# Cross-attention and expert layers on eight cores: the prologue's zero fills split and moved, fewer dummy products, another order of keys and query writes

## The chip, the cores and the metric

The kernel runs as one program on the 8 cores of one Trainium2 chip. Each core computes its own 256 of the 2,048 rows of the output. The metric is the device time of the slowest core in microseconds (us). The cores exchange nothing.

## The reference, cut to what matters

Two layers, each a cross-attention and a mixture of experts, added to the residual x (4 batches, 512 rows, 128 columns); the context has 154 rows of 96 columns for each batch.

```python
x = x + L0_xattn(layernorm(x), ctx)   # 16 heads of 8: softmax(q k^T / sqrt 8) v, then Wo
x = x + L0_ffn(layernorm(x))          # 8 experts, top 1, each expert takes its first 256 rows only
x = x + L1_xattn(layernorm(x), ctx)   # 8 heads of 64
x = x + L1_ffn(layernorm(x))          # 16 experts of width 64, top 4 within 2 of 4 groups, and a shared one
```

The limit of 256 rows for each expert counts rows over all four batches. So every core computes the first attention and the router for all 2,048 rows, and the rest for its own 256 rows.

## The kernel before

**Engines and order.** The program writes one instruction stream for each engine by hand: SP issues most transfers, GpSimd (POOL) does fills and scales rows, VectorE (DVE) does statistics, low parts and maxima, ScalarE (ACT) does copies out of PSUM and the exponentials, TensorE (PE) does products. They meet only at semaphores. The first attention runs as 8 jobs (batch and half of the head groups), each with 10 score tiles; time is counted in beats, one score tile a beat, from FIRST_BEAT = -18. Tables such as MAX_AT, VALUES_AT, TURN_AT and STATS_AT say at which beat a step stands in each engine's stream. Beats below 0 are the maxima of jobs 0 and 1, the values of three batches and the queries of batch 1. Beat 5 is the first that needs the stacked queries of batch 1 (job 2): TensorE waits there for `q_st2`.

**The prologue.** Batch 0 goes a direct way. VectorE copies the key weights three times into wk3 (L1162), TensorE multiplies them with the context (L640), ScalarE writes the high part kh (L439), VectorE the low part (L1168) and with it the direct keys into kst (L1175). In parallel VectorE takes the statistics of x (`stats`, L1136 to L1141), GpSimd the power -1/2 (`rows_scale`, L385), VectorE scales batch 0 into xn (L1148), TensorE turns it (L663), ScalarE copies it into lnT0 (L465), and four direct query products follow (L701), whose high parts go to qh (L451) and low parts to qst (L1184).

**Keys of batches 1 to 3.** One product of two instructions (L645) into PSUM bank 5, a high part (L443) and a low part (L1178) in kp, three transfers to k_parts in device memory (L318), and four back into kst, stacked by head (`stack_keys`, L340). The queries of batches 1 to 3 take the same way through q_parts: `write_queries` (L324) sends the high part twice and the low part once, `stack_queries` (L331) brings them back. For batch 1 this stands in SP's stream behind the transfer of the negated maxima of job 0 (L354).

**Zero fills.** GpSimd fills the pads of the context, then all of `keys` (L377), wgc, wogc and k1 (L378 to L380), and before the scaling of batch 2 the late part of `asked` (L399). VectorE fills zeros, the early part of `asked` (L1157) and all of v0 (L1158). 

**Dummy products.** `stay_awake(bank, n)` issues n products of 512 columns on zeros (L633). AWAKE says how many stand where: 8 at the start ("loads"), 6 and 7 before the first turning ("rows" and "scale", the latter behind a wait for ve), 3 behind it ("turned").

Of the kernel before, what the change touches and what calls it, by code (L numbers as in the profile page):

```python
# [20 lines left out]
B = 4  # L21
# [53 lines left out]
STATS_AT = {2: 3}  # L75
# [5 lines left out]
DIRECT_BANK = (1, 5, 4, 0)  # L81
VALUES_BANK = (5, 4, 5, 0)
# [24 lines left out]
AWAKE = {"loads": 8, "rows": 6, "scale": 7, "turned": 3, "first": 1, "rows1": 2, "raw": 1, "weighed": 1,  # L107
# [51 lines left out]
def build(nc, x, xT, ctxT, w_kv, w_first, w_kv1, w_late, be, cf, cb, kones, out):  # L159
# [3 lines left out]
    with es:  # L163
        def sb(name, shape, dt=F32):
# [27 lines left out]
        lowq, lowk, head = (cfs[:, cf_at[n]] for n in ("lowq", "lowk", "head"))  # L192
        cf_first, wf_first = cf_at["center"].start, wf_at["wo"].start
# [90 lines left out]
            "zeros kst_zero qst_zero qst_zero_late v0_zero k1_zero ctx_pad pads ln_xnp "  # L284
# [19 lines left out]
        def _(sp):  # L304
# [3 lines left out]
            for b in range(1, B):  # L308
# [4 lines left out]
            sp.dma_start(kst[KR:KM], kones.bitcast(F16).unsqueeze(1).broadcast_to([GH, B * NG0, CW]))\  # L313
                .then_inc(s["kones_st"], 16)

# [23 lines left out]
            def stack_keys(a):  # L339
                sp.dma_start(kst[HR * a:HR * a + HR, NG0:, a * NK:(a + 1) * NK],  # L340
                             kd[a].rearrange("t (d g) (b k) -> (t d) (g b) k", g=NG0, b=B - 1)).then_inc(s["k_st"], 16)

            sp.wait_ge(s["k_wr"], 16 * len(KPART))
            for a in range(GH):
                stack_keys(a)
            for k in range(JOBS):

# [9 lines left out]
                if k < B - 1:  # L357
                    load_queries(k + 1)
# [14 lines left out]
        def _(pool):  # L373
            g = nc.gpsimd
            g.memset(ctx_wide[:, :, 0:PAD_L], 0.0)
            g.memset(ctx_wide[:, :, PAD_L + NK:], 0.0).then_inc(s["ctx_pad"], 1)
            g.memset(keys[:].bitcast(U32), 0).then_inc(s["kst_zero"], 1)  # L377
            g.memset(wgc[:], 0.0)  # L378
            g.memset(wogc[:], 0.0)
            g.memset(k1[:], 0.0).then_inc(s["k1_zero"], 1)  # L380
# [15 lines left out]
            rows_scale(0)  # L396
            rows_scaled(1)
            pool.wait_ge(s["ln_xnp"], QT)
            g.memset(asked[KR:, NG0 * NQ // 2:].bitcast(U32), 0).then_inc(s["qst_zero_late"], 1)  # L399
            pool.wait_ge(s["qst_zero_late"], 1)  # L400
            rows_scaled(2)
# [25 lines left out]
        def _(act):  # L427
# [13 lines left out]
            a.activation(minus[:], ident, ACT.Copy, scale=-1.0).then_inc(s["minus"], 1)  # L441
# [29 lines left out]
            def values_in(b):  # L471

                act.wait_ge(s["v0_ps"], b + 1)
                if b == 0:
                    act.wait_ge(s["v0_zero"], 1)
# [7 lines left out]
            for g in range(NG0):  # L483
                direct_high(g)
# [1056 lines left out]
```

## Time and profile before

| What | us |
|---|---|
| Three runs | 162.09, 162.25, 162.77 |
| Profiled execution | 163.14 |
| Its slowest span (core 6) | 161.3 |
| Spans of all cores | 157.0 to 161.3 |
| PE busy on core 6 | 146.9 (91%) |
| DVE, ACT, POOL busy on core 6 | 106.6, 86.2, 32.1 |

A span runs from a core's first to its last instruction; the time of the execution has some more around it. The busy shares are averages over the whole span. PE's share is lower in the first 40 us, where the engines wait for one another. The granted clock of TensorE is given for each core and each stretch; 1.00 is full speed and 0.50 is half. Some of the rows below are of core 2, whose span is among the shortest, and some of core 6, the slowest.

### The profile page before, as it was taken

To read this page: it belongs to the slowest core of one execution; us is meant where nothing else is said; L and a number is where in the kernel's file an instruction comes from. 1 tells how busy PE (TensorE), PEld (TensorE's weight loads), DVE (VectorE), ACT (ScalarE), POOL (GpSimd) and SP (SyncE) were. 2 spreads that over 40 slices of the span, in tenths; PEclk is the share of its full clock that TensorE was granted. 3 is DMA by queue.
4 is the path that set the end of the run, shared out by engine and by line. 5 is a ranking of instruction groups with operands and counts; after the bars stand their busy time and mean duration, and the time that the engine had idled before them with its cause. 6 is when DMAs were issued, how large, how long until landed. Compare 5 with 4: busy or idle time off the path is not lost.

```text
span 161.3 us, 2742 instructions; the slowest of 8 cores (157.0 to 161.3 us)
## 1 busy us (share of the span) xinstructions
PE 146.9 (91%) x955; PEld 83.0 (51%) x955; DVE 106.6 (66%) x300; ACT 86.2 (53%) x189; POOL 32.1 (20%) x39
## 2 busy tenths in 40 slices
PE   7399989996998988999979999899999999999992
PEld 2144379471434334343424462433379689987782
DVE  5994773578588568597876963264447677354882
ACT  3051930238466667676656747878512449514930
POOL 8724996001800057000100000000000120001000
PEclk9969975599999999999999999999999999999999
DMA  4852130024032937404022062000000000000001
GB/s 91 218 174 67 44 66 0 4 57 140 2 83 41 333 105 251 156 0 153 0 67 90 0 181 94 4 4 0 0 0 4 0 0 0 4 0 0 2 4 33
DMA packets 7549, 9.96 MB, mean 62 GB/s; under 512 B 2056, under 2 KB 6144, under 8 KB 7408
## 3 DMA queue, kind: packets, MB, share of 16 engines
q1 hardware_dynamic: 6976, 9.33, 19.3%
q10 hardware_dynamic: 560, 0.46, 1.1%
q8 instruction: 8, 0.13, 0.3%
q14 instruction: 5, 0.04, 0.1%
HBM read 8.06 MB, written 1.67 MB: 60 GB/s over the span
## 4 chain that ended last, share of the span: by engine, by line
PE 70%; DVE 13%; DMA 7%; ACT 4%; issue 3%; SPq 1%; DVEq 0%; ACTq 0%
PE banks L776 12%; PE banks L749 9%; PE banks L763 8%; PE banks L633 4%; PE banks L680 4%; DMA asked<-negm 4%; DVE mx L1195 3%; PE banks L1076 3%; PE banks L1011 3%; PE banks L985 3%; PE banks L1105 2%; PE banks L950 2%; DMA asked<-q_parts 2%; DVE v L1158 2%; PE banks L689 2%
## 5 line engine op out<-in xcount | busy, mean ns | idle before, releaser
L1195 DVE TENSOR_REDUCE mx<-banks 128x4 f32<-128x616 f32 x64 | 49.0, 804 | 20.3 <-PE banks L749 20.0
L502 ACT ACTIVATE pt<-banks 128x512 f32<-128x512 f32 x80 | 45.3, 594 | 19.1 <-PE banks L763 18.9
L763 PE MATMUL banks<-asked,keys 128*128 128x512 f16 x80 | 29.9, 383 | 1.0 <-ACT pt L502 0.4
L749 PE MATMUL banks<-keys,asked 128*128 128x308 f16 x128 | 28.7, 315 | 2.3 <-DMA asked<-q_parts 1.2
L776 PE MATMUL banks<-pt,v 128*32 128x512 f32 x192 | 25.6, 605 | 0.0
L749 PEld LDWEIGHTS banks<-keys,asked 128*128 128x128 f16 x128 | 12.5, 107 | 14.1 <-DVE mx L1195 4.0
L763 PEld LDWEIGHTS banks<-asked,keys 128*128 128x128 f16 x80 | 8.0, 102 | 20.8 <-ACT pt L502 14.7
L417 POOL TENSOR_TENSOR rstd<-ve,consts_f 128x2 f32<-128x2 f32 x3 | 2.2, 719 | 73.4 <-DVE ve L1141 57.2
L633 PE MATMUL banks<-zeros 128*128 128x512 bf16 x36 | 11.8, 479 | 1.2 <-DVE zeros L1156 1.2
L680 PEld LDWEIGHTS banks<-wkv,ctx_wide 112*128 112x128 f32 x64 | 9.7, 229 | 0.4
L393 POOL TENSOR_SCALAR xn<-xs,mv,rstd 128x128 f32<-128x128 f32 x12 | 9.4, 793 | 0.3
L680 PE MATMUL banks<-wkv,ctx_wide 112*128 112x36 f32 x64 | 9.3, 301 | 0.0
L537 ACT ACTIVATE oT<-banks 128x512 f32<-128x512 f32 x8 | 4.8, 597 | 8.1 <-PE banks L776 8.1
L414 POOL TENSOR_SCALAR xr<-xr,w_first_s 128x2048 f32<-128x2048 f32 x1 | 5.4, 5444 | 14.2 <-DMA xr<-xT 14.2
L385 POOL TENSOR_TENSOR rstd<-ve,consts_f 128x4 f32<-128x4 f32 x4 | 4.1, 1023 | 19.5 <-DVE ve L1141 19.5
L633 PEld LDWEIGHTS banks<-zeros 128*128 128x128 bf16 x36 | 4.2, 119 | 7.1 <-issue 4.1
L776 PEld LDWEIGHTS banks<-pt,v 128*32 128x32 f32 x192 | 3.8, 108 | 6.2 <-issue 3.8
L1295 DVE TENSOR_TENSOR mxr<-banks,lnT 128x256 f32<-128x256 f32 x8 | 3.3, 422 | 5.5 <-PE banks L833 5.2
L465 ACT ACTIVATE lnT<-banks 128x512 f32<-128x512 f32 x4 | 2.4, 597 | 5.5 <-PE banks L663 5.5
L479 ACT ACTIVATE v<-banks 128x144 f32<-128x144 f32 x8 | 1.9, 302 | 6.3 <-PE banks L680 6.3
L804 PE MATMUL banks<-consts_f,oT 128*128 128x128 f32 x32 | 4.9, 276 | 0.2 <-ACT oT L537 0.2
L950 PE MATMUL banks<-w_late_s,mxr 128*128 128x128 f32 x32 | 4.9, 288 | 0.0
(208 smaller groups left out, 225.1 us busy)
## 6 DMA issues: line engine op xcount, KB each, us to landing
w_late_s<-w_late SPq DMA_DIRECT2D x4, 596.0 KB, 4.2
q_parts<-qp SPq DMA_DIRECT2D x9, 128.0 KB, 2.4
asked<-q_parts SPq DMA_DIRECT2D x6, 192.0 KB, 3.3
xs<-x SPq DMA_DIRECT2D x4, 256.0 KB, 7.5
xr<-xT SPq DMA_DIRECT2D x1, 1024.0 KB, 8.0
consts_b<-const_b SPq DMA_DIRECT2D x1, 608.0 KB
wkv<-w_kv SPq DMA_DIRECT2D x1, 451.5 KB
k_parts<-kp SPq DMA_DIRECT2D x3, 115.5 KB
```

The costliest lines, as they stand in the source:

```text
L393: g.tensor_scalar(xn[:, b, i, :], xs[:, t, :], mv[:, t, 0:1], rstd[:, t:t + 1], ALU.subtract, ALU.mult).then_inc(s["ln_xnp"], 1)
L414: g.tensor_scalar(xr[:], xr[:], bo0c, None, ALU.add).then_inc(s["xr_bias"], 1)
L502: a.activation(pt0[:, t % PT, :], ps[SCORES[t % 2]], ACT.Exp, scale=SCALE0).then_inc(s["a_exp"], 1)
L633: mm(ps[bank], zeros[:, 0:P], zeros[:], start=True, stop=True)
L680: last = mm(ps[VALUES_BANK[b]][:, w * n:(w + 1) * n], ctx_wide[:, b, WINDOW_AT[w]:WINDOW_AT[w] + P], wv0[:, WINDOWS[w][1]], start=True, st ...
L749: last = mm(ps[MAXIMA[t % 2] + r][:, 0:2 * NK], qst[:, b, g, i * P:(i + 1) * P], kst[:, key_at(b, g), r * 2 * NK:(r + 1) * 2 * NK], start= ...
L763: mm(ps[SCORES[t % 2]], kst[:, key_at(b, g), j * P:(j + 1) * P], qst[:, b, g, :], start=True, stop=True).then_inc(s["a_s"], 1)
L776: last = mm(ps[VALUES][c:c + VW, :], v0[:, k // 2, 2 * (k % 2) + g, 2 * ENTRY[j, z]:2 * ENTRY[j, z] + 2] .rearrange("p a w -> p (a w)"), p ...
L804: last = transpose(ps[VALUES][:, q * P:(q + 1) * P], oT[:, k % 2, q * P:(q + 1) * P], ident)
L950: last = mm(ps[6 + q][:, 0:D], mxr[:, e, q * P:(q + 1) * P], weT[:, e, :], start=False, stop=(e == E0 - 1))
L985: last = mm(ps[MAXIMA[n % 2] + r][:, 0:2 * NK], rows1[:, i * P:(i + 1) * P], folded[:, 2 * g + r], start=True, stop=True)
L1195: v.reduce_max(mx[:, k % 2, :, m % 2, m // 2].rearrange("p (r a) -> p r a", r=2), banks[:, at:at + 2, 0:2 * NK].rearrange("p r (a k) -> p ...
```

## The change

VectorE fills only batch 0 of v0; GpSimd fills the rest later (semaphore `v0_zero_late`). GpSimd fills `keys` in three parts: batch 0's quarter first, the next 1,920 words behind wk3, the last 1,920 behind the direct keys (`kd_st`). The fills of wgc, wogc and k1 go behind that of `asked`. The transfer of ones into kst is split in two, the later one waiting for the third part.

The dummy products "scale" (7) and "turned" (3) go and "loads" falls from 8 to 6. The key product of batches 1 to 3 moves behind the first turning and into bank 7; TensorE no longer waits for `k0_lo` before the query products but before the first beat. ScalarE makes `minus` between the high parts 1 and 2 of the queries and the high part of the keys behind `turned(0)`. On VectorE the low part of the keys goes behind the statistics of batch 1, and the statistics of batch 2 go to beat -7. SP writes the high queries of batch 1 before it loads the negated maxima of job 0, and the low ones and the stacking behind it.

```diff
-STATS_AT = {2: 3}
+STATS_AT = {-7: 2, 2: 3}
+KEYS_BANK = 7
-AWAKE = {"loads": 8, "rows": 6, "scale": 7, "turned": 3, "first": 1, "rows1": 2, "raw": 1, "weighed": 1,
+AWAKE = {"loads": 6, "rows": 6, "first": 1, "rows1": 2, "raw": 1, "weighed": 1,
+        own_keys, half_keys = NG0 * CW // 2, (NG0 + B * NG0) * CW // 4
@@ sync
             sp.wait_ge(s["kst_zero"], 1)
-            sp.dma_start(kst[KR:KM], kones...[GH, B * NG0, CW])
+            sp.dma_start(kst[KR:KM, 0:NG0], kones...[GH, NG0, CW])
+            sp.wait_ge(s["kst_zero"], 3)
+            sp.dma_start(kst[KR:KM, NG0:], kones...[GH, (B - 1) * NG0, CW])   # kones_late
...
             for a in range(GH):
                 stack_keys(a)
+            write_queries(1, 0)
+            load_negated(0)
+            write_queries(1, 1)
+            stack_queries(1)
             for k in range(JOBS):
+                if k:
+                    load_negated(k)
-                if k < B - 1:
+                if 0 < k < B - 1:
                     load_queries(k + 1)
@@ gpsimd
+            g.memset(keys[:, 0:own_keys].bitcast(U32), 0).then_inc(s["kst_zero"], 1)
             g.memset(ctx_wide[:, :, 0:PAD_L], 0.0)
             g.memset(ctx_wide[:, :, PAD_L + NK:], 0.0).then_inc(s["ctx_pad"], 1)
-            g.memset(keys[:].bitcast(U32), 0).then_inc(s["kst_zero"], 1)
-            g.memset(wgc[:], 0.0); g.memset(wogc[:], 0.0); g.memset(k1[:], 0.0)
+            pool.wait_ge(s["wk3"], len(KPART))
+            g.memset(keys[:, own_keys:half_keys].bitcast(U32), 0).then_inc(s["kst_zero"], 1)
             rows_scale(0)
+            pool.wait_ge(s["kd_st"], GH)
+            g.memset(keys[:, half_keys:].bitcast(U32), 0).then_inc(s["kst_zero"], 1)
             rows_scaled(1)
+            g.memset(v0[:, 1:]...).then_inc(s["v0_zero_late"], 1)
             g.memset(asked[KR:, NG0 * NQ // 2:].bitcast(U32), 0).then_inc(s["qst_zero_late"], 1)
+            g.memset(wgc[:], 0.0); g.memset(wogc[:], 0.0); g.memset(k1[:], 0.0)
             rows_scaled(2)
@@ scalar
-            a.activation(minus[:], ident, ACT.Copy, scale=-1.0)
-            act.wait_ge(s["k0_ps"], 1)
-            a.activation(kp[:, 0, :], ps[5][:, 0:(B - 1) * NK], ACT.Copy)
             turned(0)
+            act.wait_ge(s["k0_ps"], 1)
+            a.activation(kp[:, 0, :], ps[KEYS_BANK][:, 0:(B - 1) * NK], ACT.Copy)
+            direct_high(0); direct_high(1)
+            a.activation(minus[:], ident, ACT.Copy, scale=-1.0)
+            direct_high(2); direct_high(3)
@@ tensor
-            pe.wait_ge(s["ld_ctx"], 16)
-            mm(ps[5][...], wkv[:, 0:D], ctx[:, 1:, :]).then_inc(s["k0_ps"], 1)
             stay_awake(0, AWAKE["rows"])
-            pe.wait_ge(s["ln_ve0"], 1)
-            stay_awake(0, AWAKE["scale"])
             pe.wait_ge(s["ld_cf0"], 16)
+            turn_in(0)
+            pe.wait_ge(s["ld_ctx"], 16)
+            mm(ps[KEYS_BANK][...], wkv[:, 0:D], ctx[:, 1:, :]).then_inc(s["k0_ps"], 1)
+            pe.wait_ge(s["ln_T0"], 1)
             pe.wait_ge(s["wq3"], len(QPART))
-            turn_in(0)
-            pe.wait_ge(s["k0_lo"], 1)
-            stay_awake(5, AWAKE["turned"])
-            pe.wait_ge(s["ln_T0"], 1)
             # four direct query products
...
             pe.wait_ge(s["kd_st"], GH)
+            pe.wait_ge(s["k0_lo"], 1)
@@ vector
-            v.memset(v0[:]...).then_inc(s["v0_zero"], 1)
+            v.memset(v0[:, 0]...).then_inc(s["v0_zero"], 1)
...
-            dve.wait_ge(s["k0_hi"], 1)
-            tt(kp[:, 1, :], ps[5][...], kp[:, 0, :], ALU.subtract).then_inc(s["k0_lo"], 1)
             stats(0, QT, QT, 1)
+            dve.wait_ge(s["k0_hi"], 1)
+            tt(kp[:, 1, :], ps[KEYS_BANK][...], kp[:, 0, :], ALU.subtract).then_inc(s["k0_lo"], 1)
             # low parts of the direct queries 0 and 1
-            dve.wait_ge(s["ld_x2"], 16)
-            stats(0, 2 * QT, QT, 2)
```

## Rows read from the trace of the kernel before

**Rows 1.** Spans and mean granted TensorE clock of the cores.

```profile
core 2: 157.2 us, clock 0.989
core 3: 161.0 us, clock 0.979
core 6: 161.3 us, clock 0.958
```

**Rows 2.** Chain of waits of core 6: start, duration, what.

```profile
9.85 4.08 PE banks L633 x13
...
35.20 2.38 DMA q_parts<-qp
```

**Rows 3.** Core 2, timeline and line L1162: start, us, engine, line, shapes [idle before <-releaser].

```profile
1.18 3.48 PE L633 MATMUL banks<-zeros 128*128 128x512 bf16 x8 [1.18 <-DVE zeros L1156]
3.00 2.62 DVE L1158 MEMSET v<- 128x3072 uint32 x1 [0.70 <-issue]
...
L1162 DVE COPY wk<-wkv x3: 253/1470/1481, 5.5 to 7.0; 112x128 f32<-112x128 f32 x3
...
5.82 1.12 POOL L380 MEMSET k<- 128x1232 f32 x1
7.41 1.94 PE L640 MATMUL banks<-ctx_wide,wk 112*96 112x154 f32 x8 [2.75 <-DVE wk L1162]
```

**Rows 4.** Core 6: issues of wkv and x (start, us), and their times to landing.

```profile
0.73 0.43 ACTq L429 DMA_DIRECT2D wkv<-w_kv  x1
1.19 0.41 SPq L306 DMA_DIRECT2D xs<-x  x1
...
wkv<-w_kv ACTq DMA_DIRECT2D x1, 119.0 KB, 3.0
DMA to landing us min/median/max: 4.7/7.5/7.9
```

**Rows 5.** Core 2, timeline from the first statistics to the direct queries.

```profile
7.18 0.86 DVE L1136 BATCH_NORM_STATS2 st<-xs 128x6 f32<-128x128 f32 x4
8.81 1.01 POOL L385 TENSOR_TENSOR rstd<-ve,consts_f 128x4 f32<-128x4 f32 x1 [1.87 <-DVE ve L1141]
9.14 1.75 PE L645 MATMUL banks<-ctx_wide,wkv 112*128 112x462 f32 x2
10.33 1.10 DVE L1148 TENSOR_SCALAR xn<-xs,mv,rstd 128x128 f32<-128x128 f32 x4
...
13.77 0.60 PE L663 MATMUL banks<-consts_f,xn 128*128 128x128 f32 x4
15.05 3.67 PE L701 MATMUL banks<-lnT,wq 128*96 128x512 f32 x8
```

**Rows 6.** Core 2, timeline at the second statistics and the third maximum.

```profile
18.91 2.65 POOL L399 MEMSET asked<- 32x3072 uint32 x1
19.83 1.76 DVE L1141 TENSOR_SCALAR ve<-mv 128x4 f32<-128x4 f32 x1
21.68 0.44 PE L749 MATMUL banks<-keys,asked 128*128 128x308 f16 x2 [0.79 <-DVE mx L1195]
```

**Rows 7.** Core 2, timeline: SP's transfers, TensorE at beat 5; then cores 3 and 6.

```profile
29.69 0.70 SPq L354 DMA_DIRECT2D asked<-negm  x1
30.44 1.88 SPq L324 DMA_DIRECT2D q_parts<-qp  x3
36.70 0.44 PE L749 MATMUL banks<-keys,asked 128*128 128x308 f16 x2 [1.25 <-DMA asked<-q_parts]
...
37.56 0.69 PE L749 MATMUL banks<-keys,asked 128*128 128x308 f16 x2 [1.72 <-DMA asked<-q_parts]
40.34 0.44 PE L749 MATMUL banks<-keys,asked 128*128 128x308 f16 x2 [1.18 <-DMA asked<-q_parts]
```

**Rows 8.** Core 6: clock tenths in 40 slices; core 3: engines' busy us, clock, DMA.

```profile
PEclk9969975599999999999999999999999999999999
...
36.00:40.00 4.00, 2.44 (x12) 1.47 (x13) 1.15 (x5) 1.65 (x5) 3.44 (x5) 0.61 0.24 79
```

More of the change, by code:

```diff
@@ L283, in build @@
             "kd_ps kd_hi kd_lo kd_st qd_ps qd_hi qd_lo "
-            "zeros kst_zero qst_zero qst_zero_late v0_zero k1_zero ctx_pad pads ln_xnp "
+            "zeros kst_zero qst_zero qst_zero_late v0_zero v0_zero_late kones_late k1_zero ctx_pad pads ln_xnp "
             "k0_ps k0_hi k0_lo k_wr k_st kones_st q0_ps q0_hi q0_lo q_wr "
@@ L337, in load_queries, with load_negated @@
                 stack_queries(b)
[L339 to L346, printed above, removed]
+            def load_negated(k):
                 b, h = k // 2, k % 2
@@ L355, in _, with stack_keys @@
                     .then_inc(s["a_ng_st"], 16)
-                if k < B - 1:
+            def stack_keys(a):
+                sp.dma_start(kst[HR * a:HR * a + HR, NG0:, a * NK:(a + 1) * NK],
+                             kd[a].rearrange("t (d g) (b k) -> (t d) (g b) k", g=NG0, b=B - 1)).then_inc(s["k_st"], 16)
+            sp.wait_ge(s["k_wr"], 16 * len(KPART))
+            for a in range(GH):
+                stack_keys(a)
+            write_queries(1, 0)
+            load_negated(0)
+            write_queries(1, 1)
+            stack_queries(1)
+            for k in range(JOBS):
+                if k:
+                    load_negated(k)
+                if 0 < k < B - 1:
                     load_queries(k + 1)
@@ L440, in _ @@
                              ACT.Copy, scale=lowk[0:KR]).then_inc(s["kd_hi"], 1)
-            a.activation(minus[:], ident, ACT.Copy, scale=-1.0).then_inc(s["minus"], 1)
-            act.wait_ge(s["k0_ps"], 1)
-            a.activation(kp[:, 0, :], ps[5][:, 0:(B - 1) * NK], ACT.Copy).then_inc(s["k0_hi"], 1)
             act.wait_ge(s["ld_wf0"], 16)
@@ L473, in values_in @@
                 act.wait_ge(s["v0_ps"], b + 1)
-                if b == 0:
-                    act.wait_ge(s["v0_zero"], 1)
+                act.wait_ge(s["v0_zero" if b == 0 else "v0_zero_late"], 1)
                 win = ps[VALUES_BANK[b]][:, 0:len(WINDOWS) * NG0 * VS]\
@@ L482, in _ @@
             turned(0)
-            for g in range(NG0):
-                direct_high(g)
+            act.wait_ge(s["k0_ps"], 1)
+            a.activation(kp[:, 0, :], ps[KEYS_BANK][:, 0:(B - 1) * NK], ACT.Copy).then_inc(s["k0_hi"], 1)
+            direct_high(0)
+            direct_high(1)
+            a.activation(minus[:], ident, ACT.Copy, scale=-1.0).then_inc(s["minus"], 1)
+            direct_high(2)
+            direct_high(3)
             def folded_in(p):
@@ L643, in _ @@
                     last.then_inc(s["kd_ps"], 1)
-            pe.wait_ge(s["ld_ctx"], 16)
-            mm(ps[5][:, 0:(B - 1) * NK].rearrange("p (b k) -> p b k", b=B - 1), wkv[:, 0:D], ctx[:, 1:, :],
-               start=True, stop=True).then_inc(s["k0_ps"], 1)
             def turn_in(b):
@@ L871, in _ @@
                             pe.wait_ge(s["k_st"], 16 * GH)
+                            pe.wait_ge(s["kones_late"], 16)
                             pe.wait_ge(s["qst_zero_late"], 1)
```

18 lines of the change are left out of this document (12 added, 6 removed).

## The prediction

> **What bounds the kernel now.** I began with the spans and clocks of the cores [rows 1]. Core 2 needs 157.2 us and core 6 needs 161.3 us for the same program, so two things add up to the time: a common course, and what the slowest core loses on top. The profiled execution took 163.14 us, 1.84 more than its slowest span; the median of the runs, 162.25, is 0.89 below it. By the same 1.84 a usual run has a slowest span of 160.4, 3.2 over core 2.
>
> The chain of waits [rows 2] tells that the stretch before the steady beats is a string of waits, with one odd link: 13 dummy products, 4.08 us, stand in the chain and set when the turned rows come out. The start of core 2 [rows 3] shows why the stretch begins late. VectorE fills v (2.62 us, to 5.62) before it copies wk. Of the three copies two take 1.47 and 1.48 us and one takes 0.25; the long ones end as GpSimd's fill of k ends (5.82 + 1.12 = 6.94). TensorE starts its first real product at 7.41, having waited 2.75. The weights had landed at 0.73 + 3.0 = 3.7 and the rows of x at 1.19 + 4.7 = 5.9 [rows 4].
>
> The same hold shows a second time [rows 6]: the small operation on ve takes 1.76 us and ends at 21.59, where GpSimd's fill of asked ends (18.91 + 2.65 = 21.56); TensorE then waits 0.79 for the maximum queued behind it. The last wait is at beat 5: TensorE stands 1.25 us for the stacked queries of batch 1 [rows 7]. From there the page has TensorE over 90% busy, and I take it that a microsecond won before beat 5 arrives at the end.
>
> **The change, part by part, on core 2.**
>
> *Zero fills.* v shrinks to a quarter: 0.66 us, from 3.00 to 3.66, so VectorE is ready when the weights are (3.73). GpSimd fills a quarter of the keys first (1280 words at v's 2.62 / 3072 us a word, 1.09 us) and the context pads, is done by 3, and then waits for wk3, so nothing of its own lies beside the copies. Three copies at 0.25 make 0.76; the other bound is the 1.7 from 5.54 to 7.26 that they take today [rows 3]. I take 0.8, because the copy that ran after the fill is the like case: wk3 at 4.6, first product at 4.7 and not 7.41. The statistics of batch 0 then wait for x: 5.9 and not 7.18, 1.3 earlier [rows 5]. The power on GpSimd ends at 8.6, and xn, which on this core also waited for keys' low part, comes at 8.6 to 9.7 and not 10.33 to 11.43.
>
> What the fills cost where they now stand: the second part of the keys (1920 words, 1.64) runs on GpSimd from 4.7 to 6.3, before ve is there; the third (1.64) from 11.1, when VectorE has written the direct keys, and can hold the small ve of batch 1 by 0.2 us. Fills of v (1.96), asked (2.65) and k (1.12, and two small ones) follow xn of batch 1, 17 to 23; the values of batch 1 are copied at beat -10 and the router's fold wants its zeros at beat -5, on this count about 22 and 26. VectorE has only maxima out of PSUM then. In the trace it ran those at their usual pace beside GpSimd's work; if not, each is held at most once, 1 to 2 us in all, and that end is in the range. SP now stands for the third part of the keys, and behind it are the transfers of k_parts and keys. It comes free at 12.7 and their source at 13.2, so it costs nothing until the keys are wanted at beat 5, ten microseconds after they land.
>
> *Dummy products and the order on TensorE.* Today 13 products end at 13.93 and the four turnings at 14.37 [rows 2, 5]. Afterwards six stand behind the direct keys: keys from 4.7 to 7.1 at worst, six products at 0.43 (3.48 us for eight in [rows 3]) to 9.7, then the turnings with xn (the last tile at 9.7), done at about 10.0. The key product of batches 1 to 3 comes next, now on the path, where it had been ahead of everything: 1.75 us at half clock, half of that at full. Beside it ScalarE copies lnT. First direct query product at 10.9 to 11.8; I take 11.5, against 15.05: **-3.5 us**. The cover that goes is the busy TensorE: the fillers ran in order to keep its clock, and without them the direct products (3.67 us at full clock) could take twice that.
>
> A copy to minus and the high part of the keys now stand among ScalarE's high parts of the queries. It is paced by TensorE there (3.67 / 4 = 0.92 a group), and the extra copy costs at most 0.3; I take 0.1, inside the rounding of the 3.5. The low part of the keys, which TensorE now waits for, is there at 13.2, before the last query product at 15.
>
> *Statistics of batch 2.* They leave VectorE ahead of the first maximum, and with them the held ve: **-0.8 us** at the third maximum [rows 6]. They return at beat -7: 0.86 for four bn_stats, and about 0.6 for the rest (from 8.04 to 8.81 in [rows 5]), 1.45 in all, between two maxima of job 1. Lower bound 0 (all of it in VectorE's waits for products), upper bound 1.45. I take half, 0.7, late at beat 5. GpSimd scales the rows of batch 2 after that, 4.2 us, and the turning of batch 2 at beat 5 has about 2 us left.
>
> *High queries first.* Today SP sends the maxima (0.70) and then three transfers of q_parts, 1.88 in all [rows 7], and the last one lands 2.4 us after its issue [rows 2]. The high part is made ahead of the low part, by one product and one copy, and its two transfers (0.63 each) now go ahead of the maxima, in time in which SP has nothing else; the third is 1.25 earlier, so the stacked queries land 1.25 earlier. TensorE was ready at 36.70 - 1.25 = 35.45 and is 0.7 later through the statistics. So the queries land in step with TensorE, and what is left is 1.25 - 0.7 = **-0.55 us**; the maxima's own transfer is late by 0 to 0.2 and has 1.5 to spare before score 0.
>
> Sum on core 2: 3.5 + 0.8 + 0.55 = 4.85, span 152.35.
>
> *What the slowest core adds.* Core 3 is 0.86 behind core 2 at beat 5 [rows 7] and 3.8 at the end [rows 1]. The rest, 2.9, follows its wait there: granted clock 0.61 in 36 to 40 us [rows 8], the half level (1.2 GHz) for most of it, with TensorE idle 1.72 us before it [rows 7]. Core 6 was near the half level over three slices of the page, 20 to 32 us (7, 5 and 5 tenths), and reached beat 5 at 40.34, 3.6 behind core 2. The wait that precedes the first kind all but goes; among eight cores with less filler I keep one such loss, 2.9. 152.35 + 2.9 + 1.84 = 157.1, say **157.2 us**.
>
> A rule speaks against the change. TensorE's own rows show it first: the cores fall to the half level after stretches in which TensorE waited. The Trainium skill, "TensorE: Matmul & The Clock Gate", section "HAM oscillation — how this bites in real kernels", says that waits between bursts of products bring the clock down again and again. By it, dropping 12 of the 24 dummies would lose what it wins; the third and fourth case below are that, priced from rows.
>
> **The rivals.**
> *No half-clock stretch on any core behind the start.* Half of the cores fell behind the beat 5 wait, as core 3 did [rows 7, 8]. Then the slowest is about 1 over core 2: 152.35 + 1 + 1.84 = 155.2. Against it: core 6 fell where no fillers were and no long wait either.
> *Direct queries at half clock.* Idle between 3.8 and 4.7, thin turnings at 9 to 10, and fewer fillers: if a core enters the queries at 1.2 GHz, 3.67 becomes 7.3 and ends the gain there: 157.2 + 3.67 = 160.9.
> *Slower.* The clock stays at the half level from the turning through the first maxima: key product +0.8, queries +3.7, and core 6's long stretch +3.6 on the same core: 157.2 + 8.1 = 165.3. It decides from the point where the loss exceeds 5.0. For it: core 6 has such a stretch in 20 to 32 us, without a long wait at its head [rows 8]. Against it: on core 6 the 13 products took 0.31 each, between the 0.43 of the half level and the 0.22 of the full one, so the clock came back under them, in good time for the queries, and after the change TensorE is busy without a gap from 4.7.
> *The change doesn't do what it says.* The copies are slow by themselves (1.7), or x lands late, and TensorE isn't ready before 12.5; with the statistics costing their 1.45: 3.5 becomes 2 and 0.55 becomes 0, 159.2 to 160.
>
> **How the numbers follow.** Forecast 0.52 (its own range 155.9 to 159), no stretch 0.18, half-clock queries 0.14, slower 0.08, not as said 0.08. The range 154.7 to 161.2 leaves out the slower case and the tail of the luckiest one. Within 0.5% (161.4 to 163.1), about what a measurement here can tell from no change, lies the upper end of the third and fifth case: 0.06. Slower 0.08, faster 0.86.
>
> **What would show it.** Right: wk copies 0.25 each at 3.7; first real product at 4.7; first direct query product by 12; no wait of TensorE on VectorE at the third maximum; at beat 5 a wait under 0.5 us, which ends with VectorE rather than with the transfer; core 2's like at 152 to 153. Wrong: 0.9 us between direct products of one group rather than 0.46; granted clock near 0.5 in 12 to 20; beat 5 later than 34 on an undisturbed core; reduce groups over 0.8 us mean beside GpSimd's fills.

## The result and the profile after

The changed kernel takes **155.97 us** (median of four runs, 155.56 to 156.56); the kernel before, beside it on the same chip, takes 162.51 (162.09 to 163.01). The ratio is 0.9605 with a 95% interval of 0.9572 to 0.9639: 6.4 us, or 4.0%, faster. A second measurement on another occasion gives 156.02 and 0.9604 (0.9566 to 0.9641). The forecast was 157.2, its range 154.7 to 161.2. Executions in which one die ran longer than the other at a lower clock, or whose time lay over 1.5% above the fastest of the same kernel, are left out of the times and ratios here; the experiment on the key product had no others and gets no ratio, and the trace of the fills alone is of such a one, so both are read core by core.

The first view is the list of cores of the changed kernel, with span and mean granted TensorE clock; it answers to [rows 1].

```profile
core 0: 153.2 us, clock 0.989
...
core 2: 152.7 us, clock 1.000
...
core 4: 152.9 us, clock 1.000
```

Core 2 went from 157.2 to 152.7, and the spread has shrunk: the slowest core is 0.5 over core 2, where it was 4.1 over it. This execution took 156.15, so 2.95 lie around the slowest span; it was 1.84 before.

The second view is core 2's timeline from the start to the third maximum (start, us, engine, line, operation, tiles, and in brackets the idle time before it with what ended it). It answers to [rows 3, 5, 6].

```profile
3.79 0.63 DVE L1178 COPY wk<-wkv 112x128 f32<-112x128 f32 x3 [0.57 <-DMA wkv<-w_kv]
4.58 2.34 PE L658 MATMUL banks<-ctx_wide,wk 112*96 112x154 f32 x8 [0.66 <-DVE wk L1178]
5.82 0.87 DVE L1152 BATCH_NORM_STATS2 st<-xs 128x6 f32<-128x128 f32 x4 [1.40 <-DMA xs<-x]
6.71 2.71 PE L651 MATMUL banks<-zeros 128*128 128x512 bf16 x6
8.59 1.11 DVE L1164 TENSOR_SCALAR xn<-xs,mv,rstd 128x128 f32<-128x128 f32 x4 [0.51 <-POOL rstd L395]
9.26 0.83 PE L678 MATMUL banks<-consts_f,xn 128*128 128x128 f32 x4
9.92 0.94 PE L710 MATMUL banks<-ctx_wide,wkv 112*128 112x462 f32 x2
10.77 3.67 PE L715 MATMUL banks<-lnT,wq 128*96 128x512 f32 x8
...
12.09 0.55 DVE L1157 TENSOR_SCALAR ve<-mv 128x4 f32<-128x4 f32 x1
...
16.45 0.43 PE L763 MATMUL banks<-keys,asked 128*128 128x308 f16 x2
```

VectorE's releasers have changed kind: its copies of wk start when the weights land, its statistics when x lands, and neither behind a fill any more. The three copies take 0.63 us together (1.7 before), the first real product stands at 4.58 (was 7.41), the first direct query product at 10.77 (was 15.05). Over the eight cores the latter stood at 15.05 to 16.54 and now stands at 9.90 to 11.14. From it to the third maximum there are now 5.68 us and no wait; there were 6.63 with one of 0.79.

The third view is the same timeline at SP's transfers and at beat 5; it answers to [rows 7].

```profile
12.64 0.26 SPq L318 DMA_DIRECT2D keys<-const_k  x1
12.95 1.78 SPq L323 DMA_DIRECT2D k_parts<-kp  x3
20.29 3.27 SPq L355 DMA_DIRECT2D keys<-k_parts  x4
23.61 2.20 SPq L329 DMA_DIRECT2D q_parts<-qp  x2
24.20 0.25 ACT L549 ACTIVATE negm<-banks 32x128 f16<-32x128 f32 x1
25.93 0.71 SPq L351 DMA_DIRECT2D asked<-negm  x1
28.00 0.39 PE L777 MATMUL banks<-asked,keys 128*128 128x512 f16 x1 [0.24 <-DMA asked<-negm]
28.99 0.83 SPq L336 DMA_DIRECT2D asked<-q_parts  x2
31.81 0.44 PE L763 MATMUL banks<-keys,asked 128*128 128x308 f16 x2 [0.78 <-DMA asked<-q_parts]
```

Nothing goes out of SP between 14.73 and 20.29, while k_parts are on their way; then it issues without a break to 26.64. The negated maxima are made at 24.45 and go out at 25.93, since the two transfers of high queries ahead of them have just taken 2.20. So the first scores wait a little for them, and beat 5 still waits 0.78 for the stacked queries. Five of the eight cores wait for the maxima (0.22 to 0.67) and four for the queries (0.48 to 0.94); in the kernel before none waited for the maxima and all for the queries (1.18 to 1.72). From the first query product to beat 5 there are 21.04 us, against 21.65. From beat 5 to the end it is 120.9, against 120.5. Of the 4.5 us that core 2 gained, 4.3 were won before the first query product.

The fourth view is the chain of waits of core 0, the slowest: start, duration, what. It answers to [rows 2].

```profile
11.02 1.71 POOL keys L408
...
12.74 0.26 SPq L318
...
14.29 6.46 DMA k_parts<-kp
...
20.77 0.82 SPq L355
...
24.71 1.62 SPq L329
...
26.45 2.02 DMA asked<-negm
```

The 13 dummy products that stood in the chain of before are gone from it. Where TensorE was, there is now the new third fill of the keys on GpSimd, SP standing for it, the transfer of k_parts, and SP's own queue. On the pages of the two kernels (of core 6 before, of core 4 after) the share of transfers in the chain doubles, from 7% to 14%, and that of SP's queue rises from 1% to 5%.

### The profile page after: what moved, and what is told of

It is laid out like the page before. It is cut to its first block, busy times and chain, and to the rows that moved or that the text cites. A ratio compares the mean times of both kernels' runs of the same rounds, so it can differ in the third digit from the quotient of the medians.

```text
span 152.9 us, 2725 instructions; the slowest of 8 cores (150.7 to 153.2 us)
## 1 busy us (share of the span) xinstructions
PE 139.6 (91%) x943; PEld 79.3 (52%) x943; DVE 103.4 (68%) x300; ACT 86.3 (56%) x189; POOL 34.4 (22%) x42
## 4 chain that ended last, share of the span: by engine, by line
PE 62%; DMA 14%; DVE 10%; SPq 5%; ACT 3%; issue 3%; POOL 1%; DVEq 0%; ACTq 0%
PE banks L790 13%; PE banks L777 9%; PE banks L763 6%; DMA k_parts<-kp 4%; DMA asked<-negm 4%; DVE mx L1209 3%; PE banks L1092 3%; PE banks L1027 3%; PE banks L1001 3%; PE banks L1121 2%; PE banks L966 2%; SPq L355 2%; DMA wkv<-w_kv 2%; DMA asked<-q_parts 2%; PE banks L828 2%
## 5 line engine op out<-in xcount | busy, mean ns | idle before, releaser
L763 PE MATMUL banks<-keys,asked 128*128 128x308 f16 x128 | 27.1, 296 | 2.3 <-DVE mx L1209 1.3
L763 PEld LDWEIGHTS banks<-keys,asked 128*128 128x128 f16 x128 | 11.6, 100 | 13.0 <-DVE mx L1209 4.0
L651 PE MATMUL banks<-zeros 128*128 128x512 bf16 x24 | 8.1, 481 | 1.2 <-DVE zeros L1172 1.2
L695 PEld LDWEIGHTS banks<-wkv,ctx_wide 112*128 112x128 f32 x64 | 7.8, 192 | 0.3
L695 PE MATMUL banks<-wkv,ctx_wide 112*128 112x36 f32 x64 | 7.8, 270 | 0.0
L651 PEld LDWEIGHTS banks<-zeros 128*128 128x128 bf16 x24 | 2.8, 118 | 4.4 <-issue 2.2
L1152 DVE BATCH_NORM_STATS2 st<-xs 128x6 f32<-128x128 f32 x20 | 4.4, 279 | 0.8 <-DMA xs<-x 0.8
L1027 PE MATMUL banks<-v,pt 128*128 128x130 f32 (+1 forms) x40 | 4.8, 270 | 0.0
```

What stands on the lines that cost most here:

```text
L651: mm(ps[bank], zeros[:, 0:P], zeros[:], start=True, stop=True)
L695: last = mm(ps[VALUES_BANK[b]][:, w * n:(w + 1) * n], ctx_wide[:, b, WINDOW_AT[w]:WINDOW_AT[w] + P], wv0[:, WINDOWS[w][1]], start=True, st ...
L763: last = mm(ps[MAXIMA[t % 2] + r][:, 0:2 * NK], qst[:, b, g, i * P:(i + 1) * P], kst[:, key_at(b, g), r * 2 * NK:(r + 1) * 2 * NK], start= ...
L1027: last = mm(ps[g][:, f * (HD1 + 1):(f + w) * (HD1 + 1)].rearrange("p (w d) -> p w d", w=w), pt1[:, i, c * P:(c + 1) * P], v1[:, WINDOW[j]: ...
```

## The experiments

Times are medians, with the lowest and the highest in brackets. Ratios are against the kernel before, run beside each, with a 95% interval; they are estimates over several executions and not quotients of the two medians. "q" is the time of the first direct query product.

**Fills put back.** VectorE fills all of v at once and GpSimd the whole of keys at the start, so that neither waits for wk3 nor for kd_st; dummies and orders stay as changed.

```diff
-            g.memset(keys[:, 0:own_keys]...); ... pool.wait_ge(s["wk3"], len(KPART)); ...
+            g.memset(keys[:].bitcast(U32), 0).then_inc(s["kst_zero"], 3)
+            g.memset(wgc[:], 0.0); g.memset(wogc[:], 0.0); g.memset(k1[:], 0.0)
-            v.memset(v0[:, 0]...)
+            v.memset(v0[:]...)
```

> The changed kernel with only the zero fills put back (all of v0 on VectorE, keys, wgc, wogc and k1 at the start on GpSimd, no waits for wk3 and the direct keys). Theory (the fills hold VectorE's copies, and the fill of v0 stands ahead of them): the copies end at about 7.3 again, the first key product starts at 7.4 and not 4.6, the first direct query product at 13.2 to 13.5 and not 10.8; 158.5 us, 2.5 over the changed kernel. Rival (x lands at 5.9 and sets the start, the fills matter only for the rest): first direct query product at most 1.3 later, 157.3 us or less.

158.20 (157.92 to 159.49), ratio 0.9779 (0.964 to 0.9919). Its timeline of core 2:

```profile
3.01 2.62 DVE L1168 MEMSET v<- 128x3072 uint32 x1 [0.70 <-issue]
5.54 1.73 DVE L1172 COPY wk<-wkv 112x128 f32<-112x128 f32 x3
...
7.41 2.34 PE L652 MATMUL banks<-ctx_wide,wk 112*96 112x154 f32 x8 [3.49 <-DVE wk L1172]
...
13.39 2.81 PE L709 MATMUL banks<-lnT,wq 128*96 128x512 f32 x6
```

The first product is back at 7.41 to the hundredth, and q comes 2.6 later than with the changed kernel (12.77 to 13.85 over the cores). With everything else changed, the fills are worth 2.2 us of the 6.4. That is what is left of more: with its fills at the start SP doesn't stand for a third one, no core waits for the negated maxima, and only two wait for the stacked queries (0.44 and 0.19).

**Fills moved beside the copies.** As changed, but GpSimd doesn't wait for wk3: the second part of the keys and the fill of k run while VectorE copies.

```diff
-            pool.wait_ge(s["wk3"], len(KPART))
             g.memset(keys[:, own_keys:half_keys].bitcast(U32), 0).then_inc(s["kst_zero"], 1)
+            g.memset(wgc[:], 0.0); g.memset(wogc[:], 0.0); g.memset(k1[:], 0.0)
```

> The changed kernel with GpSimd's second fill of the keys and its fills of wgc, wogc and k1 right behind the pads, with no wait for wk3, so that GpSimd fills from 2.6 to about 5.4 us, beside the copies of wk. Theory (a fill on GpSimd holds a copy on VectorE until it ends): the copies start at 3.8 and end with the fill, at 5.5 to 6.0, one or two of them 1.5 us long; the first key product starts at 5.6 to 6.1 and not 4.6. Rival (the copies were slow for another reason, such as the fill of v0 just before them): they take 0.6 us as in the changed kernel and the key product starts at 4.6.

One run: 157.73. Core 2's timeline:

```profile
2.50 1.70 POOL L389 MEMSET keys<- 128x1920 uint32 x1
3.70 2.00 DVE L1177 COPY wk<-wkv 112x128 f32<-112x128 f32 x3 [0.48 <-DMA wkv<-w_kv]
4.26 1.12 POOL L392 MEMSET k<- 128x1232 f32 x1
5.85 2.34 PE L657 MATMUL banks<-ctx_wide,wk 112*96 112x154 f32 x8 [1.93 <-DVE wk L1177]
```

VectorE is free when the weights land, its instructions and data are those of the changed kernel, and the three copies take 2.00 instead of 0.63, ending 0.3 after GpSimd's last fill. So the copies were held by the neighbour's fills, and the wait for wk3 is what pays. The Trainium skill, "SBUF — State Buffer", section "Who interferes with whom", says that copy and tensor_scalar can take a pair of ports that VectorE shares with GpSimd, that whoever issues first has it for the whole instruction, and that tensor_reduce never contends. The rows agree: 2.00 against 0.63 here, while the 64 maxima keep a mean of 0.795 us in the changed kernel, with fills beside several of them.

**Dummy products put back** (8 "loads", 7 "scale" and 3 "turned"), the rest as changed.

```diff
-AWAKE = {"loads": 6, "rows": 6, "first": 1, ...
+AWAKE = {"loads": 8, "rows": 6, "scale": 7, "turned": 3, "first": 1, ...
```

> The changed kernel with the dummy products put back (8 at the start, 7 behind ve, 3 behind the key product). Theory (the dummies stood in the chain): they end at 11 to 12.4 us, the first direct query product starts at 12.7 to 14.2 and not 10.8; 158 to 159 us. Rival (they kept the clock up, and the gain came from elsewhere): the granted clock has fewer half-level stretches and the time stays within 0.8 of the changed kernel's 156.0.

156.02 (155.42 to 156.41), ratio 0.9626 (0.9535 to 0.9718): no different from the changed kernel, with a granted clock of 1.000 on all eight cores in the profiled execution. Core 1's timeline:

```profile
5.99 2.97 PE L651 MATMUL banks<-zeros 128*128 128x512 bf16 x13
...
10.01 0.81 PE L651 MATMUL banks<-zeros 128*128 128x512 bf16 x3
```

The same 13 products that took 4.08 in [rows 2] take 2.97 here, because the clock is full by then, and they fit in the wait for xn. Full clock is told by the products here, 0.23 us each; in the changed kernel, with two fewer at the start, the six of core 2 took 0.45 each. Over the eight cores q comes 0.8 later (mean 11.28, against 10.49), and that is not found again at the end, because less of it is left at beat 5: from q to beat 5 there are 20.2 us in the mean, against 20.8. Only two cores now wait for the negated maxima and two for the stacked queries. What q gained in the changed kernel it mostly spent waiting for SP's transfers.

**Dummy products alone taken away**, in the kernel before.

```diff
-AWAKE = {"loads": 8, "rows": 6, "scale": 7, "turned": 3, "first": 1, ...
+AWAKE = {"loads": 6, "rows": 6, "first": 1, ...
```

> The kernel before with only the dummy products taken out (6 at the start, none behind ve and behind the turning). Theory (the late start bounds, TensorE is at half clock there): the turning comes at 11.5 to 14.2 us, the low part of the keys at 13 holds the queries; first direct query product 13.3 to 15.5, 161 to 162 us. Rival (the 13 products in the chain are the bound): first direct query product at 12.5 to 13, 159.5 us.

163.73 (eight runs, 162.61 to 164.81), ratio 1.0058 (1.0014 to 1.0101). q comes at 13.6 to 15.1, some 1.4 us sooner, and the time doesn't fall; if anything it rises. The trace shows where the 1.4 us went. Core 0, the slowest (161.2):

```profile
19.70 2.30 DVE L1138 TENSOR_SCALAR ve<-mv 128x4 f32<-128x4 f32 x1
22.08 0.44 PE L746 MATMUL banks<-keys,asked 128*128 128x308 f16 x2 [1.32 <-DVE mx L1192]
```

On cores 0, 2 and 4 the small operation on ve now meets the fill of asked earlier in the fill and is held longer, 2.13 to 2.63 us (0.68 to 1.76 in the kernel before); TensorE waits 1.16 to 1.66 at the third maximum. Core 0 is then at a granted clock of 0.50 from 24 to 32 us, and from q to beat 5 these three take 25.75, 23.86 and 22.01 us. On the five others ve takes 0.17 to 0.31, and the same stretch is 20.8 to 21.3. So the dummy products did hold q back in the kernel before, and taking them out uncovered the hold of ve.

**Fills alone**, in the kernel before: its dummies, its orders, its statistics of batch 2 ahead of the first maximum. The late ones go behind the transfers of k_parts in SP's queue, so the second part of them is not as in the changed kernel.

```diff
-            g.memset(keys[:].bitcast(U32), 0).then_inc(s["kst_zero"], 1)
+            g.memset(keys[:, 0:own_keys]...); ... pool.wait_ge(s["wk3"], len(KPART)); ...
+            pool.wait_ge(s["kd_st"], GH)
+            g.memset(keys[:, half_keys:]...)
+            g.memset(v0[:, 1:]...).then_inc(s["v0_zero_late"], 1)
-            v.memset(v0[:]...)
+            v.memset(v0[:, 0]...)
```

> The kernel before with only the changed zero fills (and the ones of the keys written in two parts, the later one behind k_parts). Theory (the fills are what lets TensorE start, and the dummy products then run at full clock and cost little): key product at 4.6 to 5.0, 13 dummies in about 3 us behind the context's arrival, first direct query product at 12.5 to 13.5 and not 15 to 16; 159.5 us. Rival (the dummies are the bound, as the prediction has it): the 13 products still end at 13.5 to 14, first direct query product at 14.5 or later, 161.5 us or more.

**166.26** (three runs, 164.47 to 166.82), ratio 1.0184 (1.009 to 1.0279): slower than before, though the first product stands at 4.46 to 4.94. q, expected at 12.5 to 13.5, is there on two cores only (12.73 and 12.82); on the six others it comes at 14.44 to 16.69, for a reason told at the next experiment. And more is lost behind it. Core 7's timeline:

```profile
18.97 2.65 POOL L407 MEMSET asked<- 32x3072 uint32 x1
...
19.21 2.44 DVE L1152 TENSOR_SCALAR ve<-mv 128x4 f32<-128x4 f32 x1
...
21.73 0.69 PE L759 MATMUL banks<-keys,asked 128*128 128x308 f16 x2 [1.46 <-DVE mx L1206]
```

The same core's table of stretches (busy us of PE, PEld, DVE, ACT and POOL, with instructions in brackets, granted clock, DMA share, GB/s):

```profile
20.00:24.00 4.00, 2.54 (x14) 2.25 (x14) 2.46 (x4) 0.18 (x1) 3.88 (x5) 0.66 0.45 88
24.00:28.00 4.00, 4.00 (x20) 3.56 (x18) 2.31 (x3) 1.08 (x3) 3.88 (x9) 0.50 0.01 4
28.00:32.00 4.00, 4.00 (x14) 2.63 (x14) 1.51 (x2) 0.49 (x2) 0.24 (x4) 0.50 0.00 0
32.00:36.00 4.00, 4.00 (x23) 2.73 (x21) 2.31 (x3) 1.61 (x4) 0.00 (x0) 0.63 0.00 0
```

The small operation on ve, 0.17 us when it runs alone, ends at 21.65, right behind the fill of asked (18.97 + 2.65 = 21.62). The maximum queued behind it holds TensorE for 1.46 us, and from there the clock is at the half level (1.2 GHz) for most of 16 us (20 to 36), in the last twelve of which TensorE is busy throughout. Cores 0, 3 and 7 have this; their spans are 163.7, 163.9 and 164.2, those of the others 156.2 to 159.0. In each of the kernel's six executions one to four cores have a mean clock of 0.945 to 0.958 and spans of 162.2 to 165.0. It looks like the stretch of core 6 in [rows 8], drawn out.

**Fills and the statistics' move**, in the kernel before: to the kernel above is added only that the statistics of batch 2 go to beat -7.

```diff
-STATS_AT = {2: 3}
+STATS_AT = {-7: 2, 2: 3}
-            dve.wait_ge(s["ld_x2"], 16)
-            stats(0, 2 * QT, QT, 2)
```

> The kernel of b1_fills (the kernel before with the changed fills), with the statistics of batch 2 at beat -7 as in the change. Theory (in b1_fills GpSimd's fill of v, 2.0 us, and then that of asked hold the small ve by up to 2.4 us, TensorE stands up to 1.5 us for a maximum, and its clock is at the half level for some 14 us after it): without that wait the long half-clock stretches go on all or nearly all cores, and the time falls from 166 to 158 to 160. Rival (the half clock comes from the other order on TensorE, or from the chip): the stretches stay, 164 us or more.

160.87 (159.66 to 161.99), ratio 0.9874 (0.9816 to 0.9931). There is no ve in that place, TensorE doesn't wait there, and 5.4 us come back. The granted clock is 1.00 from 20 to 36 us on all cores, where it was 0.50 on three for most of that time. So the held ve, and the clock behind it, made the fills alone a loss.

The gain is still only 1.3%, and the rows ahead of q show why. The slowest core, 2 with 160.2, and then core 5 with 154.3:

```profile
9.77 1.91 PE L655 MATMUL banks<-ctx_wide,wkv 112*128 112x462 f32 x2 [3.47 <-DMA ctx_wide<-ctxT]
11.47 5.11 PE L643 MATMUL banks<-zeros 128*128 128x512 bf16 x13
...
7.87 1.04 PE L655 MATMUL banks<-ctx_wide,wkv 112*128 112x462 f32 x2 [0.96 <-DMA ctx_wide<-ctxT]
8.75 2.97 PE L643 MATMUL banks<-zeros 128*128 128x512 bf16 x13
```

The key product of batches 1 to 3 stands in its old place, ahead of the dummy products, and TensorE now gets to it before the rest of the context has landed. Two cores wait 0.96 and 1.38 us for it, keep the full clock, and have q at 12.84 and 12.98. The six others wait 1.51 to 3.47, their granted clock is 0.59 to 0.81 in 8 to 12 us, the 13 products take up to 5.11, and q comes at 14.33 to 17.70. It is the same in the kernel with the fills alone.

**Statistics put back**, the rest as changed.

> The changed kernel with the statistics of batch 2 back ahead of the first maximum. By the prediction 0.8 us is lost at the third maximum and 0.7 comes back at beat 5: the distance from the first direct query product to the third maximum grows by 0.8 and more, if GpSimd's fill of v at 17 to 19 us now holds ve, and the time is 156.0 to 156.8. Rival (VectorE's load is what counts, wherever it stands): no change at all, 155.8 to 156.2.

155.55 (155.03 to 156.81), ratio 0.9563 (0.9493 to 0.9633): no different from the changed kernel. On seven cores ve comes ahead of the fills, beside GpSimd's scaling of rows, and takes 0.17 to 0.31. On the eighth, core 4, whose queries took 5.37, it meets them again:

```profile
17.03 2.02 POOL L411 MEMSET v<- 128x2304 uint32 x1
17.23 1.84 DVE L1157 TENSOR_SCALAR ve<-mv 128x4 f32<-128x4 f32 x1
19.15 0.44 PE L763 MATMUL banks<-keys,asked 128*128 128x308 f16 x2 [0.84 <-DVE mx L1211]
```

That core is this kernel's slowest, 154.8, though its late queries are reason enough. So the place of the statistics costs nothing that can be measured in the changed kernel, and 5.4 us with the fills alone.

**The key product of batches 1 to 3 put back ahead of the dummies and the turning**, the rest as changed.

```diff
+            pe.wait_ge(s["ld_ctx"], 16)
+            mm(ps[KEYS_BANK][...], wkv[:, 0:D], ctx[:, 1:, :]).then_inc(s["k0_ps"], 1)
             stay_awake(0, AWAKE["rows"])
             pe.wait_ge(s["ld_cf0"], 16)
             turn_in(0)
-            pe.wait_ge(s["ld_ctx"], 16)
-            mm(ps[KEYS_BANK][...], wkv[:, 0:D], ctx[:, 1:, :]).then_inc(s["k0_ps"], 1)
```

Its high part on ScalarE and its low part on VectorE go back with it.

> The changed kernel with the key product of batches 1 to 3 and its two parts back ahead of the dummy products and the first turning. Theory of the prediction (the product, 0.9 to 1.75 us, goes onto the path behind the turning, and leaves the front where it was in TensorE's way only if the context is late): it now waits for the context at 7.6 to 8.3, six dummies follow, the turning ends 0.5 to 1.5 later and the first direct query product comes 0 to 0.5 later, while k_parts goes out 1 us earlier; 155.5 to 156.5 us. Rival (its old place was much of the late start): first direct query product over 1 us later, 157 us or more.

The four executions took 160.14, 162.68, 175.75 and 176.01; the trace is that of 162.68. In the three others cores 0 to 3 take 153.9 to 157.4, where the changed kernel's take 150.4 to 154.1. So the rival came true, with a loss of some 2.5 us by these cores. q runs from 10.84 (core 3) to 14.60 (core 5). The rows of core 5's timeline:

```profile
8.59 1.91 PE L707 MATMUL banks<-ctx_wide,wkv 112*128 112x462 f32 x2 [2.92 <-DMA ctx_wide<-ctxT]
10.29 2.77 PE L651 MATMUL banks<-zeros 128*128 128x512 bf16 x6
```

On core 3 the same product starts at 7.38, having waited 1.30, and the six dummy products take 1.46.

With the early start TensorE is ready for this product before its data are there: the rest of the context lands at 7.4 on the one core and at 8.6 on the other. Core 3 loses nothing (span 151.6). Core 5 waits 2.92, and what follows runs at half clock up to the turning, product by product nearly twice as long as on core 3 (2.77 and 1.46); its span is 157.0. All eight cores wait for the context here, 0.64 to 2.99, and core 3 and core 1 alone have q before 13. Core 2, the slowest with 160.6, waits 2.29, and its clock is 0.50 in 8 to 16 us. The granted clock doesn't tell all of it: core 0 shows 1.00 throughout and yet needs 2.77 for its six products, as at the half level, so in the first 10 us the length of the products is the safer sign. In the kernel before, this product came at 9.14 [rows 5] and the wait could not be seen.

**SP's old order**, the rest as changed.

```diff
-            write_queries(1, 0)
             load_negated(0)
+            write_queries(1, 0)
             write_queries(1, 1)
```

> The changed kernel with SP's old order (negated maxima of job 0 ahead of all queries of batch 1). By the prediction the stacked queries land 1.25 us later, of which 0.5 to 1.25 reaches the end: 156.5 to 157.2 us. Rival (SP is held by the four transfers of the keys until 23.5, so the high queries no longer go early and they push the maxima back by 1.5 us instead): the wait for the maxima at score 0 goes, the stacked queries come 0.4 later at most, and the time is within 0.4 of 156.0.

157.14 (156.42 to 157.27), ratio 0.9686 (0.9571 to 0.9802). The wait for the negated maxima is gone, and at beat 5 there is a wait for q_parts on all cores (0.76 to 1.21). The median is 1.2 above the changed kernel's, but the intervals overlap, and in the profiled execution the slowest span is one core's half-clock stretch (core 2, 154.5, the others 151.0 to 152.3). The traces say more: from q to beat 5 it takes 20.9 us in the mean of the cores, against 20.8 and 21.1 in the changed kernel's two. Up to beat 5 the order is worth nothing that shows, where 1.25 was expected of it; whether it is worth anything for the whole was not settled.

**The late ones behind k_parts.** The transfer of late ones and its wait for GpSimd's third fill go behind the three transfers of k_parts, the rest as changed.

```diff
-            sp.wait_ge(s["kst_zero"], 3)
-            sp.dma_start(kst[KR:KM, NG0:], kones...)
...          # the k_parts transfers
+            sp.wait_ge(s["kst_zero"], 3)
+            sp.dma_start(kst[KR:KM, NG0:], kones...)
```

> The changed kernel with the later transfer of ones and SP's wait for the third part of the keys put behind the three transfers of k_parts. Theory (that wait and that transfer push back k_parts, which holds SP until 23.5 us, so that the queries and the maxima go late): k_parts goes out at 11.5 and not 12.9, SP is free 1.5 to 2 us earlier, the waits for the maxima at score 0 (0.24 us) and for the queries at beat 5 (0.78) go; 155.2 us. Rival (transfers of k_parts take 6 us for their own sake, or the low part at 12.8 sets them): the four transfers of the keys still start at 20, and the time stays at 156.0.

155.34 (three runs, 154.08 to 155.37), ratio 0.9566 (0.9492 to 0.9640). Core 2's timeline:

```profile
10.88 2.43 SPq L320 DMA_DIRECT2D k_parts<-kp  x3
13.36 0.51 SPq L323 DMA_DIRECT2D keys<-const_k  x1
18.88 3.27 SPq L356 DMA_DIRECT2D keys<-k_parts  x4
22.55 1.21 SPq L330 DMA_DIRECT2D q_parts<-qp  x2
```

The last of the k_parts is out at 13.3 and not at 14.7, the keys follow at 18.9, the query transfers take 1.21 and not 2.20, and no core waits for the negated maxima. Three cores out of eight wait for the queries at beat 5, 0.15 to 0.35, where it was four in the changed kernel, 0.48 to 0.94. From q to beat 5 it takes 20.0 us in the mean, against 20.8. As this may be the better version, it and the unaltered changed kernel were run once more side by side.

> The kernel of i1_ones once more, against the changed kernel on the same chip. Theory (SP freed 1 to 1.5 us earlier takes away the wait for the maxima at score 0 and most of that for the queries at beat 5): 0.5 to 1.0 us under the changed kernel, 155.0. Rival (the difference seen between chips was noise): within 0.3 of it.

> The changed kernel once more, on the same chip as the next one, to compare the two: 155.5 to 156.5 us; the slowest of eight cores has at least one core with a half-clock stretch in about half the executions.

155.48 (five runs, 154.57 to 156.03), ratio 0.9555 (0.9509 to 0.9601), against 156.02 (six runs, 155.66 to 156.74), ratio 0.9604 (0.9566 to 0.9641). Both times it is 0.5 to 0.6 us ahead, and both times the intervals overlap: most of the waits have gone, a gain is likely, and it isn't shown.

## Why the prediction was right in size, and where its steps were wrong

The edits are not additive. The medians, and the ratios to the kernel before as it ran beside each:

```
fills alone                166.26            1.0184
dummies alone              163.73            1.0058
before                     162.03 to 162.51  1
fills and statistics       160.87            0.9874
changed, fills put back    158.20            0.9779
changed, SP's old order    157.14            0.9686
changed, dummies put back  156.02            0.9626
changed                    155.97, 156.02    0.9605, 0.9604
changed, late ones later   155.34, 155.48    0.9566, 0.9555
changed, statistics back   155.55            0.9563
```

**The start on VectorE: right.** Copies forecast at 3.7 and 0.8 us, measured 3.79 and 0.63; first product 4.7 and 4.58; statistics 5.9 and 5.82; xn 8.6 and 8.59. The ve of batch 1 is held to 0.55, by 0.4 where 0.2 was forecast. The two experiments on the fills show the hold as its cause.

**The -3.5 before the queries: the sum nearly right (-4.28 on core 2), what it would be worth at the end wrong.** The prediction read the 13 dummy products in the chain [rows 2] as what the time was spent on. They did hold the turning up: xn was ready at 11.43 on core 2 and the products ended at 13.93, and without them q comes 1.4 us sooner in the old kernel and 0.8 in the changed one. But neither reaches the end (163.73, ratio 1.0058, and 155.97 against 156.02). In the old kernel the earlier course meets the fill of asked on three cores; in the changed one it waits for SP's transfers. What had to change first was the start: with the first product at 4.6 and no wait behind it, the 13 run at full clock (2.97 instead of 4.08) and fit in the wait for xn. The term was 0.7 too small because the key product cost next to nothing in its new place. It took 0.94, from 9.92 to 10.86, beside ScalarE's copy of the turned rows, which the queries need and which ended at 10.72 (10.12 + 0.60, in core 2's trace); q came at 10.77.

**The key product "now on the path": priced as a cost, and it was a protection.** In its old place TensorE waits for the rest of the context: up to 3.47 us with the fills and the statistics changed, up to 2.99 with all else changed, with the half clock behind it. The prediction moved the start forward by 2.8 us and did not ask when the context lands. The old place has no ratio of its own, but by the cores compared above the new one is worth some 2.5 us, as much as the fills.

**The statistics, -0.8 at the third maximum: right there** (0.95 less from q to the third maximum, without the wait), but nothing in the whole, since putting them back costs nothing that can be measured in the changed kernel. With the fills alone the same move is worth 5.4. What decides is whether ve meets a fill: the split of the fills puts longer fills behind the rows of batch 1, and the early start takes ve out of their way.

**High queries first, -0.55: the figure came out (-0.61 from q to beat 5, statistics included), the reasoning did not.** With the -0.8 that had to be -1.35; 0.74 is missing. The prediction said that SP's wait for the third part of the keys "costs nothing until the keys are wanted at beat 5". The forecast of 12.7 for SP was right (12.64). What failed is the next step: it stopped at the keys' own use and did not follow SP's queue. The k_parts went out from 12.95 to 14.73 rather than 11.51 to 14.24, took 5.6 us to be ready for their reader (4.2 before), and the four transfers of keys behind them held SP until 23.56. So the high queries, which were to go in time in which SP has nothing else, took 2.20 and not 1.25, the negated maxima went 1.5 late where 0 to 0.2 was forecast, and beat 5 waits 0.78 with the transfer as its releaser, where under 0.5 and VectorE stood. With SP's old order the stretch from q to beat 5 is the same within 0.2, so the order itself brought none of the 1.25 that was its reason. Why the k_parts take longer is open: with the ones moved behind them they still take 5.6.

**The span of core 2, 152.35 forecast and 152.7 measured, is near by luck.** Ahead of q 0.8 more was won than forecast, between q and beat 5 0.7 less, and behind beat 5 0.4 was lost where nothing was forecast.

**What the slowest core adds, 2.9: too much.** The slowest span is 153.2, 0.5 over core 2, though cores 0 and 5 do have a half-clock stretch (clock 0.989; core 0 at 0.62 in 28 to 32 us). The rival without any such stretch is nearer for this term, at 1. Against it stands the time around the span, 2.95 here and 2.06 to 2.86 in the three other runs, where the prediction carried 1.84 over from one execution. The two errors, some 2.4 too much and 1.1 too little, and a core 2 that is 0.35 over its forecast, make the 156.15 of the profiled run out of 157.1.

**The slower rival** had part of its mechanism right, a long stretch at half clock, and it was real in the kernel with the fills alone (from the first query product to the first score 18.3 us on core 2 and 23.3 on core 7). But the queries ran at full clock there (3.67 on all cores), where it had priced +3.7, and the long stretch begins behind a wait of 1.37 to 1.46 for the third maximum, where it saw none at its head. The changed kernel has no wait there. With the statistics moved and nothing else, the wait and the stretch go together. The rule weighed before the run, the Trainium skill, "TensorE: Matmul & The Clock Gate", section "HAM oscillation — how this bites in real kernels", says that waits between bursts bring the clock down. The rows agree that the clock falls behind waits: in the kernel with fills and statistics it was 0.59 to 0.81 in 8 to 12 us on the six cores that had waited longest for the context, and 1.00 on the two others. They don't show how long it then stays down: behind waits of 1.32 and 1.66 at the third maximum (dummies alone, cores 0 and 2) the stretches were far from equal, with spans of 161.2 and 159.0, and core 4 with 1.16 had none there. Fewer dummies were no loss in the changed kernel; in the kernel before they cost a little (1.0058), and there the trace of the slowest core shows the held ve ahead of the stretch.

## What to carry to other kernels

A filler in the chain of waits may well hold up what stands behind it; that doesn't make it worth time at the end. Ask first which wait comes next once it is gone, and price the filler against that one. When a start is moved forward, list when every later transfer lands and every neighbour's long fill runs; what was hidden by lateness (the context here, ve under the fill of asked there) is the next bound. Edits that each lose alone can win together, so judge a split of fills with the move that takes small VectorE operations out of their way.

## What was not expected of the hardware

- A single fill of GpSimd held a VectorE operation of 0.17 us for 2.44 and 1.84 us, up to the end of the fill. Fills one behind the other made three copies that take 0.63 together last 2.00. Scaling of rows on GpSimd, 0.8 us apiece, left the same operation at 0.17 to 0.31.
- Behind a wait of 1.46 us the granted clock stood at 0.50 for eight whole microseconds in which TensorE is shown busy for all of the 8.00 (fills alone, core 7, 24 to 32 us). A full row of busy time is no sign of the full clock.
- SP's issues are not of one length: two transfers of q_parts took 2.20 us right behind the four of keys in the changed kernel, and 1.21 where 0.4 us lay between.
- 1.74 to 3.29 us lie around the slowest span, from one execution to the next of kernels that differ only at their start. In the kernel before it was never over 1.91, in some thirty executions.
